# Graph network on one core: a PSUM ring of eight banks, one gate a group and one-hots made earlier in the summing stage of the edge MLP

**Profile.** How to read it: one execution, slowest core, us unless ns; L and a number is a source line. 1 busy time by engine, 2 the same in 40 slices (tenths; PEclk the granted TensorE clock), 3 DMA queues, 4 the chain that set the end, 5 groups by cost and what they waited for, 6 DMA issues and landing times. The chain is left out here.

```text
span 6421.4 us, 73701 instructions
## 1 busy us (share of the span) xinstructions
PE 3919.6 (61%) x19983; PEld 3075.5 (48%) x19983; DVE 2174.0 (34%) x4653; ACT 1423.3 (22%) x3080; POOL 2885.9 (45%) x2799
## 2 busy tenths in 40 slices
PE   4333451567577751667466769888951669626697
PEld 2112121567433321667255646676741658426686
DVE  7444690324565530115411102333530112101134
ACT  0000000001243330112200126443420223302235
POOL 2555407664466666661555540000136660366602
PEclk8566675555576675555555569999975555755569
DMA  3000131111255561111434436564631222412235
GB/s 99 2 2 2 41 118 34 41 42 42 96 219 206 210 261 24 24 23 45 161 96 99 111 110 206 180 184 172 229 127 33 69 69 89 145 35 69 69 107 177
DMA packets 338830, 653.60 MB, mean 102 GB/s; under 512 B 181544, under 2 KB 183461, under 8 KB 323001
## 3 DMA queue, kind: packets, MB, share of 16 engines
q1 hardware_dynamic: 146365, 478.88, 21.3%
q0 software_dynamic: 87808, 66.01, 6.2%
q10 hardware_dynamic: 104316, 104.42, 4.8%
HBM read 325.18 MB, written 336.74 MB: 103 GB/s over the span
## 5 line engine op out<-in xcount | busy, mean ns | idle before, releaser
L1157 PE MATMUL e_ring<-e_msgs,e_hot 128*128 x6272 | 1420.7, 414 | 1064.5 <-issue 1042.3
L1157 PEld LDWEIGHTS e_ring<-e_msgs,e_hot 128*128 128x128 f32 x6272 | 1383.9, 328 | 1102.7 <-issue 1101.1
L973 POOL DMA_INDIRECT e_msgs<-y,index_D x784 | 741.4, 946 | 625.1 <-POOLq L79 246.0
L1052 DVE TENSOR_TENSOR e_hot<-e_nodes,keys_D 128x2048 f32<-128x2048 f32 x147 | 336.9, 2292 | 1591.0 <-remote 842.2
L601 POOL DMA_INDIRECT list_D<-d_place,d_target x392 | 454.3, 1159 | 331.2 <-DVEq L555 215.4
L973 POOL DMA_INDIRECT e_msgs<-y,index_S x392 | 401.5, 1024 | 380.7 <-DVE index_S L1038 199.3
L601 POOL DMA_INDIRECT list_S<-s_place,s_target x392 | 390.4, 996 | 363.6 <-DVEq L555 248.3
L1385 POOL DMA_INDIRECT m_far<-x,index_S x392 | 388.1, 990 | 358.0 <-DMA pairs_by_edge<-m_far 231.1
L1535 PE MATMUL m_ring<-rows,m_hot 128*128 x1568 | 377.1, 425 | 214.6 <-issue 212.2
L973 POOL DMA_INDIRECT e_msgs<-x_by_relation,index_D x392 | 374.1, 954 | 204.7 <-issue 107.6
L1535 PEld LDWEIGHTS m_ring<-rows,m_hot 128*128 128x128 f32 x1568 | 347.6, 326 | 245.1 <-issue 243.8
(11 more groups left out here) (381 smaller groups left out, 5776.7 us busy)
## 6 DMA issues: line engine op xcount, KB each, us to landing
x_by_relation<-d_stage SPq DMA_DIRECT2D x98, 1024.0 KB
agg<-e_stage ACTq DMA_DIRECT2D x147, 256.0 KB
m_keyrow<-keys_by_step SPq DMA_DIRECT2D x49, 512.0 KB
rows<-pairs_by_edge SPq DMA_DIRECT2D x49, 512.0 KB
messages<-rows SPq DMA_DIRECT2D x98, 256.0 KB
rows<-messages SPq DMA_DIRECT2D x49, 512.0 KB, 4.1
sums<-m_stage ACTq DMA_DIRECT2D x98, 256.0 KB, 2.5
n_in<-x SPq DMA_DIRECT2D x28, 896.0 KB, 4.6
```

What stands on the lines that cost most here:

```text
L973: pool.indirect_dma_start(out=msgs[:, (i % HELD) * D:(i % HELD + 1) * D], out_offset=None, in_=source, in_offset=bass.IndirectOffsetOnAxis ...
L1052: nc.vector.tensor_tensor(hot[g % 2][:, :, :], bc(nodes[:, 0:P].unsqueeze(1), [P, GS, P]), bc(order["keys"][:, g * GS:(g + 1) * GS].unsque ...
L1157: mm = nc.tensor.matmul(ring[:, bass.ds(bucket, D)], hot[g % 2][:, k, :], msgs[:, bass.ds(tile, D)], start=False, stop=False, skip_group_c ...
```

**Old kernel.**

- median of 3: 6411.78 us (6396.78 to 6448.77)
- profiled execution: 6423.16 us, span 6421.4 us, granted TensorE clock 0.636 over the whole span
- expansion, L1535: first to last matmul: about 3140 to 3700 us, PE busy 377.1, idle before its matmuls 214.6
- products: about 3700 to 4081 us: PE busy 267.9 of 320 us from 3750 on, clock 0.88
- sums, L1592: 1568 matmul records (two a float32 matmul): 4089.7 to 4369.6 us, PE busy 227.6, idle before them 60.7, of it 52.3 "issue" in 47 times, 8.4 for the first gate
- sums: one-hots of VectorE, L1500: 49 of 2.29 us; idle before them 156.0 us for TensorE's groups
- sums: granted clock: 0.96 in the first 60 us, 1.00 after

**Task.**

```python
def _L2_gnn_ref(h, row, col, dist, eW1, eb1, eW2, eb2, nW1, nb1, nW2, nb2):
    edge_in = jnp.concatenate([h[row], h[col], dist], axis=1)   # 64 + 64 + 1
    e = jax.nn.silu(edge_in @ eW1 + eb1)                        # 128
    e = jax.nn.silu(e @ eW2 + eb2)                              # 128
    agg = jax.ops.segment_sum(e, row, num_segments=h.shape[0])
    node_in = jnp.concatenate([h, agg], axis=1)
    return jax.nn.silu(node_in @ nW1 + nb1) @ nW2 + nb2

x = _layernorm(x + _L0_gnn_ref(x, edge_index), axis=-1)
x = _layernorm(x + _L1_gnn_ref(x, L1_gnn_W, edge_index, edge_type_8, 50000, 50000), axis=-1)
x = _layernorm(x + _L2_gnn_ref(x, src, dst, edge_weight1, ...), axis=-1)
x = _layernorm(x + _L3_gnn_ref(x, edge_index, ...), axis=-1)
```

**Patch.** In the sums the ring has eight PSUM banks, where it had four; the transposes' and the products' banks become banks 4 to 6 of it. Eight blank matmuls clear the ring at the start of the pass, and ScalarE blanks banks 4 to 7 again after the products. There is one gate a group, with the tiles and banks that its second half needs. The one-hots are compared with the node numbers in SBUF and no longer with a PSUM copy. Those of the first two groups are made ahead of products 90 and 91, and inside the loop VectorE makes those of group g + 2 ahead of the gate of group g (before: those of g + 1). The first eight batches of messages are fetched from product 74 on, every third quad.

```diff
--- before.py
+++ after.py
@@ -1331,11 +1331,11 @@
         table = region.bitcast(I32)[0:1, later + 12 * QE:later + 12 * QE + STEPS]
         stage = [sb(f"stage{r}", [P, 512]) for r in range(RING)]
         blank = sb("blank", [P, 512])
-        ring = ps("ring", [P, RING * 512])
-        nodes = ps("nodes", [P, 512])
-        p_t = ps("p_t", [P, QE])
-        p_1 = ps("p_1", [P, QE])
-        p_2 = ps("p_2", [P, QUAD, HID])
+        WIDE = 2 * RING
+        ring = ps("ring", [P, WIDE * 512])
+        p_t = ring[:, RING * 512:(RING + 1) * 512]
+        p_1 = ring[:, (RING + 1) * 512:(RING + 2) * 512]
+        p_2 = ring[:, (RING + 2) * 512:(RING + 3) * 512].rearrange("p (t f) -> p t f", f=HID)
         s_land = K["slots_dma"]
         before = K["landed"]()
         s_keyrow = [sem(f"keyrow{r}") for r in range(HOTS)]
@@ -1359,7 +1359,6 @@
         s_b2 = sem("b2")
         s_e2 = sem("e2")
         s_blank = sem("blank")
-        s_nodes = sem("nodes")
         s_table = sem("table")
         s_ready = sem("ready")
         s_hot = sem("hot")
@@ -1434,6 +1433,15 @@
                 sp.dma_start(kept[:, q * QE:(q + 1) * QE], e2[q % 2]
                              ).then_inc(s_kept[q % 2], 16)
 
+            def fetch(b):
+                r = b % WSLOTS
+                if b < WSLOTS:
+                    for h in range(2):
+                        sp.wait_ge(s_kept[h], 16 * (b + 1))
+                sp.dma_start(msgs[:, r * batch:(r + 1) * batch], kept[:, b * batch:(b + 1) * batch]
+                             ).then_inc(s_back[r], 16)
+
+            fetched = {QUADS - 3 * (WSLOTS - b): b for b in range(WSLOTS)}
             for c in range(3):
                 load_pair(c)
             for q in range(3):
@@ -1450,21 +1458,23 @@
                     load_weights(q + 3)
                 if q >= 1:
                     keep(q - 1)
+                if q in fetched:
+                    fetch(fetched[q])
             keep(QUADS - 1)
             for h in range(2):
                 sp.wait_ge(s_kept[h], 16 * (QUADS // 2))
             for b in range(BATCHES):
                 r = b % WSLOTS
+                if b < WSLOTS:
+                    continue
                 if b >= WSLOTS:
                     used = sp.value_load(order["used"][0:1, b - WSLOTS:b - WSLOTS + 1], min_val=1, max_val=GROUPS)
                     sp.wait_ge(s_half, used * 2)
-                sp.dma_start(msgs[:, r * batch:(r + 1) * batch], kept[:, b * batch:(b + 1) * batch]
-                             ).then_inc(s_back[r], 16)
+                fetch(b)
 
         @block.vector
         def _(dve):
             nc.vector.memset(blank[:, :], 0.0).then_inc(s_blank, 1)
-            nc.vector.tensor_copy(nodes[:, 0:P], K["iota"][:, 0:P]).then_inc(s_nodes, 1)
             def turned(g):
                 dve.wait_ge(s_keyrow[g % HOTS], 16 * (g // HOTS + 1))
                 if g >= HOTS:
@@ -1481,7 +1491,17 @@
                 dve.wait_ge(s_turned, g + 1)
                 dve.sem_inc(s_start, 1)
 
+            def one_hots(g):
+                if g >= HOTS:
+                    dve.wait_ge(s_half, 2 * (g - HOTS) + 2)
+                nc.vector.tensor_tensor(hot[g % HOTS][:, :, :], bc(K["iota"][:, 0:P].unsqueeze(1), [P, GS, P]),
+                                        bc(order["keys"][:, g * GS:(g + 1) * GS].unsqueeze(2), [P, GS, P]),
+                                        ALU.is_equal).then_inc(s_hot, 1)
+
+            dve.wait_ge(s_step, GROUPS)
             for q in range(QUADS):
+                if QUADS - 8 <= q < QUADS - 8 + HOTS - 1:
+                    one_hots(q - (QUADS - 8))
                 dve.wait_ge(s_p2, q + 1)
                 if q >= 2:
                     dve.wait_ge(s_e2, q - 1)
@@ -1489,35 +1509,25 @@
                                         bc(weights["b2"][:, :].unsqueeze(1), [P, QUAD, HID]), ALU.add
                                         ).then_inc(s_b2, 1)
 
-            nc.vector.tensor_scalar(table, order["table"][:, :], (WHELD - 1) << 6 | (RING * QUAD - 1) << 22, None,
+            nc.vector.tensor_scalar(table, order["table"][:, :], (WHELD - 1) << 6 | (WIDE * QUAD - 1) << 22, None,
                                     ALU.bitwise_and).then_inc(s_table, 1)
             dve.wait_ge(s_table, 1)
             nc.vector.tensor_scalar(table, table, 1, None, ALU.logical_shift_left).then_inc(s_table, 1)
 
-            def one_hots(g):
-                if g >= HOTS:
-                    dve.wait_ge(s_half, 2 * (g - HOTS) + 2)
-                nc.vector.tensor_tensor(hot[g % HOTS][:, :, :], bc(nodes[:, 0:P].unsqueeze(1), [P, GS, P]),
-                                        bc(order["keys"][:, g * GS:(g + 1) * GS].unsqueeze(2), [P, GS, P]),
-                                        ALU.is_equal).then_inc(s_hot, 1)
-
-            one_hots(0)
             for g in range(GROUPS):
-                if g + 1 < GROUPS:
-                    one_hots(g + 1)
-                for e in (2 * g, 2 * g + 1):
-                    tiles = dve.value_load(order["halves"][0:1, e, 0:1], min_val=1, max_val=T)
-                    banks = dve.value_load(order["halves"][0:1, e, 1:2], min_val=1, max_val=QUADS)
-                    dve.wait_ge(s_ready, tiles)
-                    dve.wait_ge(s_free, banks)
-                    if e == 2 * g:
-                        dve.wait_ge(s_hot, g + 1)
-                    dve.sem_inc(s_go, 1)
+                if g + HOTS - 1 < GROUPS:
+                    one_hots(g + HOTS - 1)
+                tiles = dve.value_load(order["halves"][0:1, 2 * g + 1, 0:1], min_val=1, max_val=T)
+                banks = dve.value_load(order["halves"][0:1, 2 * g + 1, 1:2], min_val=1, max_val=QUADS)
+                dve.wait_ge(s_ready, tiles)
+                dve.wait_ge(s_free, banks)
+                dve.wait_ge(s_hot, g + 1)
+                dve.sem_inc(s_go, 1)
 
         @block.tensor
         def _(pe):
             pe.wait_ge(s_blank, 1)
-            for r in range(RING):
+            for r in range(WIDE):
                 nc.tensor.matmul(ring[:, r * 512:(r + 1) * 512], blank[:, 0:P], blank[:, :], start=True, stop=True)
             for g in range(GROUPS):
                 _, at = nc.values_load_multi_w_load_instructions(
@@ -1576,18 +1586,17 @@
             for g in range(GROUPS):
                 _, at = nc.values_load_multi_w_load_instructions(
                     table[:, g * GS:(g + 1) * GS], [mybir.EngineType.PE], min_val=0,
-                    max_val=((RING * QUAD - 1) * HID << 16) + (WHELD - 1) * HID,
+                    max_val=((WIDE * QUAD - 1) * HID << 16) + (WHELD - 1) * HID,
                     skip_runtime_bounds_check_because="both parts are masked to their rings before they are stored")
-                pe.wait_ge(s_go, 2 * g + 1)
+                pe.wait_ge(s_go, g + 1)
                 for k in range(GS):
                     if k == HS:
                         mm.then_inc(s_half, 1)
-                        pe.wait_ge(s_go, 2 * g + 2)
                     tile = nc.s_assert_within(
                         at[k] & 0xffff, 0, (WHELD - 1) * HID,
                         skip_runtime_bounds_check_because="the tile is masked to the ring before it is stored")
                     bucket = nc.s_assert_within(
-                        at[k] >> 16, 0, (RING * QUAD - 1) * HID,
+                        at[k] >> 16, 0, (WIDE * QUAD - 1) * HID,
                         skip_runtime_bounds_check_because="the bucket is masked to the ring before it is stored")
                     mm = nc.tensor.matmul(ring[:, bass.ds(bucket, HID)], hot[g % HOTS][:, k, :],
                                           msgs[:, bass.ds(tile, HID)], start=False, stop=False,
@@ -1640,15 +1649,20 @@
             for r in range(RING):
                 act.wait_ge(s_apart[r], 16 * ((BATCHES - 1 - r) // RING + 1))
             act.sem_inc(s_free, RING)
+            act.wait_ge(s_b2, QUADS)
+            act.wait_ge(s_e1, QUADS)
+            act.wait_ge(s_ht, QUADS)
+            for r in range(RING, WIDE):
+                nc.scalar.copy(ring[:, r * 512:(r + 1) * 512], blank[:, :]).then_inc(s_free, 1)
             for m in range(QUADS):
-                r = m % RING
+                r, of = m % RING, m % WIDE * 512
                 done = act.value_load(order["half_banks"][0:1, m // 2, m % 2:m % 2 + 1], min_val=1, max_val=2 * GROUPS)
                 act.wait_ge(s_half, done)
                 if m >= RING:
                     act.wait_ge(s_store[r], 16 * (m // RING))
-                nc.scalar.copy(stage[r][:, :], ring[:, r * 512:(r + 1) * 512]).then_inc(s_stage, 1)
+                nc.scalar.copy(stage[r][:, :], ring[:, of:of + 512]).then_inc(s_stage, 1)
                 act.wait_ge(s_stage, m + 1)
-                nc.scalar.copy(ring[:, r * 512:(r + 1) * 512], blank[:, :]).then_inc(s_free, 1)
+                nc.scalar.copy(ring[:, of:of + 512], blank[:, :]).then_inc(s_free, 1)
```

**Estimate beforehand.** The prediction took TensorE to set the pace in the sums, 49 groups of 5.7 us each. Its terms, 26 + 3 - 5 - 7, gave 17 us more, so 6428 us, range 6400 to 6465.

**After the run.** The edit cost 0.69% of the run time.

The changed kernel takes 6463.67 us (median of 13 runs, 6438.49 to 6483.84), the kernel before 6417.70 us (median of 13 runs). The ratio is 1.0069, with a 95% interval of 1.0048 to 1.009: 31 to 58 us more. One execution of each was profiled, with spans of 6421.4 and 6475.3 us. The sums and the stretch from the last addition of the products to them account for 46.7 of the 53.9 us between them. Of the rest, 1.6 us lie ahead of that addition and 5.6 us behind the sums; executions of one kernel differ by more (6438.49 to 6483.84 us).

What follows compares the result with a forecast made beforehand.

Steps and rivals of the forecast that it cites:

- The late gate: Sums: each next group starts 0.55 us later, as its gate opens only after the preceding group; 26 us over 48 groups.
- The way to a loss of some 120 us: Sums: gate waits for the one-hots' end, about 2.3 us more a group, some 110 us, ending near 6535 us.
- The clock: TensorE in the sums: longer gaps could also drop the clock; no size given, not in the sum.
- The middle gate: Sums: removing each group's second gate saves 0.15 us a group, 7 us in all.
- The start: Between products and first sum: messages and one-hots are ready, leaving only table steps and a load; about 5 us less.
- The four blank matmuls: Pass start: four more blank matmuls cost up to 6.7 us; counted as 3, as that stage has idle time later.
- Eight banks and node numbers from SBUF: Sums: they buy nothing, since no bank and no one-hot is waited for after the first group.

**Why the prediction was right in its direction and its largest delay, and too small by more than half.**

The forecast was 17 us more, at 6428 us in a range of 6400 to 6465; measured were 44 to 46 us more (ratio 1.0069, 6463.67 us), barely inside the range. That it lies inside at all is partly luck: the term that makes nearly half of the loss was not in the sum, and the bound of 6465 us is worked out from nothing that the prediction names. The 17 us were counted from 6411.78 us, the median of the first three runs.

**The main cause, shown.** In the sums, VectorE now makes the one-hots of group g + 2 ahead of the gate of group g. They reuse the buffer of group g - 1, so VectorE's program, and with it the gate, stands still until TensorE has finished that group; in the kernel before, the gate had been raised a whole group early (the one raised at 4181.5 us let in the group that started at 4187.0). TensorE's idle time before a group grew from 1.15 to 1.66 us, and its granted clock over the stage fell from 0.99 to 0.87. The sums grew from 280.0 to 331.3 us. The kernel before with this order alone took 330.2 us for them and was slower by a ratio of 1.0081; the changed kernel with the gate put back ahead of the one-hots took 280.0 us for them and had a ratio of 1.0009 to the kernel before. So this order is needed for the loss, and enough for it.

**The late gate: right.** The sequence was read from the old trace: one-hots released, two register loads, gate raised 1.3 us after the group's end, another 0.35 us to the matmul, so 0.55 us more than TensorE's own table load made it wait; 26 us in all. Measured: gaps of 1.66 for 1.15 us, 27.6 us more idle time in the stage, and a stage 25.8 us longer than before when the clock was kept up. That register loads and semaphores run on while the one-hots execute was right too. The way to a loss of some 120 us that was named, a gate that waits for the end of the one-hots, did not happen: the gate was raised at 4182.1 us and they ended at 4183.1.

**The clock: the step that failed.** The prediction said in one short sentence that longer gaps could drop the clock, gave it no price and left it out of the sum. It was the other half of the loss. PE was busy for 251.4 us with the same 1568 records that took 227.6 us, 23.8 us more, and groups of 4.5 us stand beside groups of 5.7 to 5.8 us. In the trace of the changed kernel the granted clock was 1.00 over a group of 4.50 us and 0.77 over the next, of 5.83 us, with 0.50 in the middle of that one. That the gaps' idleness is what lowers it was shown by two matmuls of zeros put into each gap of the kernel with the late gates alone: the real matmuls started just as late, the clock went from 0.87 to 1.00, their busy time from 252.0 to 226.0 us and the stage from 330.2 to 305.8 us. The Trainium skill, page "TensorE: Matmul & The Clock Gate", section "A second HAM failure mode: psum-queue depth-cycling", tells of a kernel in which frequent short idles between groups of matmuls made the clock swing between its two levels; the groups of two lengths and the mean of 0.87 here agree with it.

The price could have been had beforehand from bounds. In the expansion stage of the old profile the clock was at its lower level. A stretch of its timeline with 92 records of the same 128x128 float32 matmuls, and the view by stretches around it (clock third from the end):

```profile
3401.81 20.39 PE L1535 MATMUL m_ring<-rows,m_hot 128*128 x92 [0.39 <-issue]
```

```profile
3400.00:3470.00 70.00, 53.41 (x229) 50.18 (x228) 9.01 (x7) 8.24 (x14) 36.67 (x36) 0.50 0.48 118
```

That is 0.222 us a record, against 0.144 us in the sums (32 records in 4.60 us). By this estimate the sums' 227.6 us of busy time would have been some 54% longer at 1.2 GHz all the time, roughly 120 us more. Any chance of a swing put a term of some tens of us on one side of the sum.

**The middle gate: wrong.** 7 us less were counted for taking away the second gate of a group, since one group in the timeline before took 4.39 us and the next 4.53. With the gate order put back, the changed kernel has one gate a group and takes 280.0 us for the sums, as with two, and PE's busy time is 227.8 us for 227.6. The reading was wrong as well: the row of 4.39 us holds 31 records, because the stretch that was shown begins inside the group. Shown whole, from the trace of the kernel before:

```profile
4175.55 4.60 PE L1592 MATMUL m_ring<-rows,m_hot 128*128 x32 [0.98 <-issue]
```

Whole groups near it take 4.53 to 4.74 us with the second gate, and 4.54 to 4.75 us without it.

**The start: right.** About 5 us less were expected from early messages and one-hots. The stretch from the last addition of the products to the first sum fell from 8.35 to 3.69 us, so 4.7 us.

**The four blank matmuls: near enough.** 3 us were counted. They took 2.7 us (9.42 for 6.74 us), since the rate rose on the way: one weight load every 0.85 us at first, one every 0.43 us in the second half. The stretch from the first blank matmul to the last of the expansion grew by 1.1 us (598.0 to 599.1, from 3131.4 to 3730.5 in the changed kernel). That is too little to be told from noise: in the three kernels tried afterwards it was 603.6 to 609.4 us.

Put together for the two profiled executions: 26 to 28 us from late gates, 24 us from the clock, 4.7 us back at the start; the other 7 us of the 53.9 between their spans lie outside the sums, and no run tells them from noise. The prediction's sum, 26 + 3 - 5 - 7, has the right first term, lacks the second and has 7 us of gain that do not exist. Eight banks and node numbers from SBUF bring nothing measurable in the sums, as forecast: VectorE's one-hots took 2.29 us from either memory. By the times, VectorE did at some points wait for one of the four banks before it raised a group's second gate: its semaphore instruction from 4183.8 us lasted 1.17 us, until ScalarE's blanking of a bank had ended at 4184.91. With eight banks none lasted over 0.05 us. The kernel before raised that gate ahead of need, so TensorE lost nothing by it.

**What to carry to other kernels.**

Where one engine both prepares buffers and opens gates for another, put the gate first: each wait in its program delays everything behind it. Preparing further ahead with the same number of buffers makes the preparation wait for a later point, and whatever stands behind it waits too.

When a change lengthens short gaps on TensorE that recur every few microseconds, price the clock as well as the gap. Here 0.5 us more idle in a period of 5.7 us cost another 0.5 us a group through the clock; compare the length of equal groups and the granted clock of the stage before and after.

A timeline row at the edge of the stretch shown can be a part of a group: look at its count of records before two rows are compared. Here a row of 31 records beside one of 32 passed for a gate's cost of 0.15 us, and made a term of 7 us that did not exist.

**What the runs showed of the hardware that was not expected.**

The granted clock is sensitive to small changes in idleness: with gaps of 1.0 to 1.2 us between groups of 4.5 to 4.7 us it settled at 1.00, with gaps of 1.66 us it swung, to a mean of 0.87, and groups of 32 records took turns at some 4.5 and 5.7 us. Two matmuls of zeros a gap (0.68 us as the timeline has them) brought it back to 1.00, and the stage with this added work was 24.4 us shorter than without.

VectorE's register loads and the raising of the gate ran while its one-hots executed: the gate was up 1.25 us after the start of an instruction of 2.29 us. In the kernel before, which loaded the counts of a second gate behind the first, that next load, begun at 4181.6 us, took 0.90 us where others took 0.28 to 0.29, and ended with the one-hots at 4182.5. Why it was held is not shown.
